# Two normalisations on ScalarE for the first ten groups, the mask through ScalarE's queue, and a new order of steps

**Trace summary.** One profiled execution on the slowest core, in us unless ns is written; L12 is line 12 of the kernel. 1 busy time (PEld: TensorE's weight loads), 2 busy tenths in 40 slices (PEclk: granted clock), 3 DMA queues, 4 the chain that ended last, 5 costly groups with the idle time before them and its releaser, 6 DMA issues. The chain is left out here.

```text
span 1036.7 us, 30330 instructions; the slowest of 8 cores (1028.4 to 1036.7 us)
## 1 busy us (share of the span) xinstructions
PE 920.9 (89%) x10011; PEld 607.6 (59%) x10011; DVE 825.5 (80%) x3344; ACT 752.6 (73%) x1526; POOL 645.6 (62%) x1102
## 2 busy tenths in 40 slices
PE   5757887988789999899889999898999999999998
PEld 2536776767646666565555666666556665554444
DVE  5457798899989888987887888998888987677551
ACT  1325585767788878798777888777887888967764
POOL 2696756567676567665755767675665665467432
PEclk9768998889899999999899999999999999999999
DMA  8100000000012101111011111110120012113221
GB/s 178 19 1 9 10 6 5 6 10 6 5 38 73 41 11 37 41 42 41 9 38 37 46 38 45 42 32 16 42 71 20 24 33 68 40 38 107 70 74 41
DMA packets 30854, 39.12 MB, mean 38 GB/s; under 512 B 7336, under 2 KB 30082, under 8 KB 30436
## 3 DMA queue, kind: packets, MB, share of 16 engines
q1 hardware_dynamic: 30700, 37.19, 13.5%
HBM read 33.49 MB, written 3.69 MB: 36 GB/s over the span
## 5 line engine op out<-in xcount | busy, mean ns | idle before, releaser
L1817 ACT ACTIVATE ht<-ps,packed 128x392 f32<-128x392 f32 x512 | 268.2, 591 | 38.6 <-PE ps L1099 28.1
L1109 PE MATMUL ps<-ht,we 128*64 128x392 f32 x1024 | 195.8, 506 | 2.6 <-ACT ht L1817 0.8
L1099 PE MATMUL ps<-xs,we_hi 128*128 128x392 f16 x512 | 170.1, 332 | 3.7 <-DVE tt L1337 1.3
L1099 PE MATMUL ps<-xs,we_lo 128*128 128x392 f16 x512 | 169.1, 330 | 0.0
L1565 POOL TENSOR_TENSOR sc<-sc,mx 113x392 f32<-113x392 f32 x128 | 109.1, 869 | 49.9 <-DVE mx L1285 49.4
L1464 DVE SCALAR_TENSOR_TENSOR yg<-ps,packed,gb 128x392 f32<-128x392 f32 x128 | 77.4, 618 | 42.9 <-PE ps L1109 29.8
L1109 PEld LDWEIGHTS ps<-ht,we 128*64 128x64 f32 x1024 | 64.1, 136 | 77.4 <-issue 61.2
L1537 POOL TENSOR_TENSOR rs<-ve,cs 98x4 f32<-98x4 f32 x96 | 99.4, 1035 | 14.0 <-DVE z L1256 1.1
L1654 ACT ACT_TABLE_LOAD x72 | 92.4, 1283 | 11.0 <-DMA packed<-in_wts 8.3
L1099 PEld LDWEIGHTS ps<-xs,we_hi 128*128 128x128 f16 x512 | 51.0, 100 | 55.6 <-ACT ht L1817 13.5
L952 PE MATMUL ps<-cs,pr 113*98 113x113 f32 x512 | 71.5, 285 | 11.0 <-DVE sc L1280 4.4
(11 more groups left out here) (205 smaller groups left out, 2262.9 us busy)
## 6 DMA issues: line engine op xcount, KB each, us to landing
gb<-gates SPq DMA_DIRECT2D x128, 196.0 KB, 3.7
out_y<-yo SPq DMA_DIRECT2D x32, 98.0 KB
xg<-in_x SPq DMA_DIRECT2D x29, 98.0 KB
bias<-in_rel SPq DMA_DIRECT2D x1, 1200.5 KB, 12.8
bias<-in_w SPq DMA_DIRECT2D x2, 512.0 KB
packed<-in_wts SPq DMA_DIRECT2D x1, 871.5 KB, 7.0
gb<-in_amask SPq DMA_DIRECT2D x2, 300.1 KB
we<-in_w SPq DMA_DIRECT2D x1, 512.0 KB
```

What stands on the lines that cost most here:

```text
L1099: last = pe.matmul(bank(f"in{b}", g)[:, 0:GTOK], we1[half][:, 128 * b:128 * (b + 1)], xs[:, g.j % 2, :], start=(half == 0), stop=(half == 1))
L1109: last = pe.matmul(bank(f"out{p}", g)[C * e:C * (e + 1), 0:GTOK], we2[:, b, :], ht[:, b % 8, :], start=(h == 0), stop=(h == 1), skip_group ...
L1817: act.activation(ht[:, b % 8, :], bank(f"in{b}", g)[:, 0:GTOK], ACT.Gelu, bias=be1[:, b:b + 1], scale=1.0 / WSCALE).then_inc(S["h_ready"], 1)
```

**Old kernel.**

| what | before |
|---|---|
| time, median of 3 runs | 1045.55 us (1041.68 to 1110.63) |
| time of the profiled execution | 1038.48 us |
| its span, slowest of 8 cores | 1036.7 us (1028.4 to 1036.7) |
| TensorE busy | 920.9 us, 89% |
| VectorE busy | 825.5 us, 80% |
| ScalarE busy | 752.6 us, 73% |
| GpSimd busy | 645.6 us, 62% |
| granted TensorE clock, mean of core 0 | 0.954 |

**Computes.**

```python
def _L0_conv_ref(x, ...):                  # windows of 7 x 7, shifted by 3
    y = _ln(x, ln1_w, ln1_b)
    attn = softmax(q * scale @ k + bias[rel_index] + attn_mask)
    x = x + (attn @ v) @ proj_w.T + proj_b
    z = _ln(x, ln2_w, ln2_b)               # the second normalisation
    h = _ln(gelu(z @ fc1_w.T + fc1_b), ln3_w, ln3_b)
    return x + (h @ fc2_w.T + fc2_b)

t = _to_tokens(x)
t = t + _L1_attn_ref(_ln_t(t), ...)        # u = _ln_t(t); kv = k.T @ v over the whole image
t = t + _L1_ffn_ref(_ln_t(t), ...)         # 8 experts, the 2 best of each token

def _layernorm(x):                         # what all of these normalisations do to 64 channels
    return (x - mean(x)) / sqrt(var(x) + eps)
```

**Change tried.** For groups 0 to 9 the normalisations to `z2` and `u` move from VectorE to ScalarE. GpSimd forms mean times inverse deviation, ScalarE turns its sign and then makes each tile as `rs * x + shift`. Later groups keep VectorE's steps. The two transfers of the mask go from SyncE's queue to the head of ScalarE's. All due times and the places of the extra products are new; in the new table the position bias (`pos1`) stands ahead of the scaling of the expert weights (`w1hi`) on ScalarE.

```diff
-    act="""pos1 w1hi zh zt qs kt exp pt0 pt1 pt2 pt3 os ot z2h z2t ge0 ge1 hnt0 hnt1 uh uts sq sl sd sn sr""",
-    pool="""w1lo bi0 bi1 r1 pw1 mm1 zl keB sub0 sub1 sub2 sub3 r2 pw2 x1b r3 pw3 ru pwu tu""",
+    act="""pos1 w1hi zh zt qs kt exp pt0 pt1 pt2 pt3 os ot n2e z2e z2h z2t ge0 ge1 hnt0 hnt1 nue ue uh uts sq sl sd sn sr""",
+    pool="""w1lo bi0 bi1 r1 pw1 mm1 zl keB sub0 sub1 sub2 sub3 r2 pw2 m2e x1b r3 pw3 ru pwu mue tu""",
...
+EARLY_GROUPS = 10
+EARLY = "mue nue ue m2e n2e z2e".split()
+LATE = "u z2".split()
...
-    mixp0: 23024 43271 65540 83735
+    mixp0: 24138 44617 65897 84872
...
-    w1hi: 2156
...
-    pos1: 2734
...
+    pos1: 2818
+    w1hi: 3042
...
 AWAKE = """
-    G: 6x17
     comb: 31x17
-    fc10: 4x3 9x4
-    fc2: 1x2 4x4 5x4 8x4
-    k: 0x6 1x6 5x6 6x6
-    logit: 24x2
-    oT: 0x4 1x4
-    onT: 2x2 4x4
-    pT0: 2x5 5x5 10x3
-    proj: 1x4 3x4
-    s00: 5x8 10x9 12x7
-    s10: 3x1 7x6
-    uT: 6x2
-    z2T: 0x8 8x1
-    zT: 0x7 5x2
+    fc2: 1x4 3x2
+    hT0: 6x2
+    k: 0x12 1x6 8x4
+    logit: 24x4
+    oT: 0x4 2x2 4x8 8x1
+    onT: 4x6
+    out3: 23x6 31x1
+    pT0: 6x5
+    proj: 1x4
+    s00: 0x3 1x7 5x3 6x5 7x6 9x5 12x1
+    s10: 3x6 9x2 12x1
+    uT: 3x6 4x11
+    v: 4x1 5x2 6x3
+    z2T: 0x13 5x7
...
+            if step in EARLY or step in LATE:
+                return (n < EARLY_GROUPS) == (step in EARLY)
...
-            sp.wait_ge(cleared, 1)
-            for w in range(2):
-                sp.dma_start(mask_sb[w * C:w * C + WA, 0:TILES * WA].rearrange("q (p k) -> q p k", k=WA),
-                             amask.rearrange("(p w) q k -> w q p k", w=2)[w]).then_inc(mask_in, 16)
...
+            def mean_early(g, L, signal, read):
+                now(pool, read, g, -2)
+                now(pool, f"rstd_{L}", g)
+                pool.tensor_tensor(shift[L][:, g.j % 2, 0, :], mv[L][:, g.j % 2, :, 0], rs[L][:, g.j % 2, :], ALU.mult).then_inc(S[signal], 1)
...
+            act.wait_ge(cleared, 1)
+            for w in range(2):
+                act.dma_start(mask_sb[w * C:w * C + WA, 0:TILES * WA].rearrange("q (p k) -> q p k", k=WA),
+                             amask.rearrange("(p w) q k -> w q p k", w=2)[w]).then_inc(mask_in, 16)
...
+            def shift_early(g, L, signal):
+                now(act, signal, g, 0, 0)
+                act.activation(shift[L][:, g.j % 2, 1, :], shift[L][:, g.j % 2, 0, :], ACT.Copy, bias=1.0 if L == "1" else 0.0, scale=-1.0)\
+                    .then_inc(S[signal], 1)
+
+            def normalize_early(g, L, dst, tiles, shifted, signal):
+                now(act, shifted, g)
+                for t in range(GT):
+                    last = act.activation(dst(t), tiles(t), ACT.Identity, bias=shift[L][:, g.j % 2, 1, t:t + 1], scale=rs[L][:, g.j % 2, t:t + 1])
+                last.then_inc(S[signal], 1)
+
+            def early_2(g):
+                now(act, "z2lo_ready", g, -1)
+                normalize_early(g, "2", lambda t: z2[:, t, :], lambda t: x1[:, t, :], "shift_2", "z2_ready")
+
+            def early_u(g):
+                now(act, "ulo_ready", g, -1)
+                now(act, "tu_ready", g, -1)
+                normalize_early(g, "u", lambda t: u[:, t, :], lambda t: tt[:, g.j % 2, t, :], "shift_u", "u_ready")
```

**After the run.** Change in run time: +1.8%.

The changed kernel takes 1062.12 us, median of 7 runs (1059.29 to 1085.78), beside 1045.97 us for the kernel before, median of 7 as well. The ratio of the two is 1.0182, with a 95% interval of 1.0155 to 1.0209; the two medians alone give 1.0154. So it is slower by 1.5 to 2%. In some executions the cores of one die show a lower clock and a longer time; ratios and intervals leave these executions out. The profiled execution took 1059.29 us, with a span of 1057.5 us on its slowest core.

The account below looks back on a forecast made before the run. TensorE was taken to bound the whole run, VectorE the first image's stretch where the change acts. From 1045.55 us, 9 and 1 us were subtracted, giving about 1035 us, with a range of 1016 to 1054 us.

Parts of the forecast that it names:

- after the first image TensorE sets the pace and keeps nearly all its work, so the gain should survive: Behind the first image: TensorE leads with 139.48 of 150 us from 500 to 650 us, so the early gain lasts.
- The first image's gain: First image: of 30 us taken from VectorE, 8 to 10 us come back, limited by TensorE's idle share and a longer chain.
- The load on the engines: From 150 to 250 us: VectorE falls from 91.03 to near 75 us, ScalarE rises to about 82, TensorE becomes the busiest.
- a pass of 64 columns: ScalarE's new normalisation passes in groups 0 to 9: 0.23 us each, some 2.2 us a group with small ones, 22 us in all.
- The start-up: Before the first softmax: mask transfer off SyncE's queue, first bias tile earlier, position bias ahead of expert weights; -2 to +2 us.
- The way named for the other side: Early groups: ScalarE's added 22 us delays each, run ends 11 us later, near 1056 us; slower by over 2%: 0.11.

**Why the prediction was wrong.**

**Main cause.** The change was forecast to win about 1% (1035 us) and lost 1.5 to 2%: 1062.12 us beside 1045.97 us, ratio 1.0182. The new table of due times fetches the second half of the gates ahead of the first in 14 of 32 groups, while VectorE needs the first half first. Exchanging the two due times back in those 14 groups, with nothing else touched, took the changed kernel to 1041.25 us, level with the kernel before at 1041.78 us (ratio 1.0009, interval 0.9980 to 1.0038). Exchanging them in 12 groups of the kernel before, with nothing else touched, raised it to 1067.14 us (ratio 1.0282, interval 1.0202 to 1.0361). An issue of a gates transfer takes SyncE's queue 0.6 us, four follow each other, and the two that VectorE waits for moved from the front of the four to the back: the way from the first issue to VectorE's step grew from 4.27 to 6.06 us in the group whose timeline was read, and from 4.8 to 6.5 us in the median of the 14 groups on all cores. VectorE's total wait for gates grew from 10.9 us in the kernel before to 27.7 us. With this wait taken out of both kernels (fixed numbers in place of the gates), the two differ by 0.3% instead of 1.8%.

**The step that failed: "after the first image TensorE sets the pace and keeps nearly all its work, so the gain should survive".** TensorE does keep its work there, but being busy 139.48 of 150 us (136.78 after the change) did not shield it from the other engines' order. All engines work through fixed lists, so a VectorE that waited 2.68 us for a transfer freed a PSUM bank late, and TensorE waited 2.13 us behind it. Between the first and the last output TensorE's idle time rose by 10.8 us (43.6 to 54.4). Its time at 1.2 instead of 2.4 GHz rose by 22.2 us (5.1 to 27.3). At half the clock up to half of that, 11 us, is lost, an estimate; in one place, 16 products that took 0.89 us at the higher level took 1.37 us, where the clock fell behind such a wait. With the halves in order idle time is back at 44.7 us and the time at the lower clock at 17.1 us. The prediction gave the new due times behind the first image no cost, and no reason for that; it did not look for steps whose order had turned.

**The first image's gain, forecast as 8 to 10 us, was right in size.** The first output comes 9 us earlier (312 for 321 us, median of the cores). The reason given, VectorE relieved by 30 us, is only half of it, so the size was partly luck. With the old order of steps the same move lost 28 us by that point (349 us, whole time 1073.94 us), and with the new order and the normalisations left on VectorE the first output came at 336 us (whole time 1088.95 us). In the first image, order and move pay only together.

**The load on the engines.** VectorE was to fall from 91.03 to near 75 of 100 us in the stretch from 150 to 250 us and was at 82.60: the moved passes had taken 17.8 us there, and VectorE filled 9.4 us with other steps. ScalarE was to rise to about 82 and was at 81.05. This agreement is luck and hides a mis-sized term: a pass of 64 columns was estimated at 0.23 us and took 429 ns, and ScalarE's added work was 32.5 us instead of 22. What made up for most of the rest is that in the new order ScalarE loads another table of functions (`ACT_TABLE_LOAD`) 11 times instead of 17 between 60 and 290 us, at 1.283 us each, 7.7 us less. The estimate ran a line through passes of 392 and 512 columns; the new passes read scale and bias from memory, per partition, and those did not. The trace of the kernel before had a row for this: passes of 392 columns with a bias read per partition took 591 ns, those without 495. The Trainium skill, "ScalarE: Activation LUTs", section "What ACT_TABLE_LOAD costs", gives 186 ns plus 0.833 ns a column with immediate scale and bias, and about 93 ns more for each operand read per partition. For 64 columns and two such operands that is an estimate of 425 ns; the trace agrees with 429 ns.

**The start-up, forecast as -2 to +2 us, held.** The weights landed at 10.39 instead of 8.36 us, and ScalarE's first instruction moved from 8.27 to 26.72 us behind the mask's transfers. The first softmax started at 58 us in both.

**The way named for the other side, ScalarE's passes delaying each early group so that the run ends near 1056 us, did not happen.** The time landed on that side, but the early groups were ahead of the old kernel's (first output 312 for 321 us).

**What stays open.** With the halves in order the first output comes 12 us earlier than in the kernel before, and the last only 2 us earlier, so some 10 us of the new late order are not explained. The lead is gone once already at group 7 (501 us against 503). TensorE's busy time between the first and the last output is 674.9 us against 665.2, and its time at the lower clock 17.1 us against 5.1; on all 8 cores the clock fell at least twice between 466 and 527 us, in the kernel before on 2 cores only. Which step is at fault was not tried. Nor was it found why the early part of the change followed by the old late order, 5 us ahead at the first output, ends level (1042.5 us beside 1040.58 us). How much of the first image's gain comes from ScalarE's fewer table loads (12 instead of 20 before the first output) was not tried either.

**What to carry to other kernels.**

When a change brings a new schedule, compare the order of the steps as well as the work: look first for pairs whose order has turned, above all transfers that share one queue and whose reader needs them in a fixed order. Moving work to another engine and re-ordering for it are one change: with the move alone the kernel lost 3.2%, with the new order alone 4.6%. Check such a change at a milestone between its stages: the first image's gain and the later loss were seen only there.

**What the runs showed beyond that.**

- Twelve pairs of issues, 12 to 18 hundredths of a microsecond apart in the table, were worth 25 us of 1042 us when exchanged: about 2 us a group, on an engine other than the busiest.
- A VectorE product with two inputs in SBUF (`kexp`) took 6.92 us while GpSimd's bias tiles ran beside it; its median over the 32 groups is 0.56 us. The Trainium skill, "SBUF — State Buffer", section "Who interferes with whom", says that such a VectorE instruction contends with a GpSimd instruction that reads SBUF. The row agrees: VectorE comes free with the end of GpSimd's run, at 58.2 for 57.8 us. No run here tried it apart, and beside GpSimd's small steps (98 x 4) the product kept its 0.56 us.

```profile
51.30 6.92 DVE L1273 TENSOR_TENSOR kexp<-kt,cs 128x392 f32<-128x392 f32 x1 [0.70 <-ACT kt L1679]
...
52.55 1.64 POOL L1580 TENSOR_TENSOR sc<-sc,mx 113x392 f32<-113x392 f32 x2
...
54.15 3.65 POOL L1526 TENSOR_TENSOR bias<-ht,gb 113x392 f32<-113x392 f32 x4
```

- The mask's two transfers held SyncE's queue for 13.57 us, issued behind the other loads, and ScalarE's for 24.46 us, issued among them.
